# Wider border corrections and fused steps in a test-time-training scan, and two narrow products turned into wide ones

**Trace summary.** The page is one execution under the profiler, slowest core; times in us unless marked ns, Lnnn a source line. Parts: engine busy times, 40 slices in busy tenths (PEclk is TensorE's granted clock), DMA queues, the critical chain, the costliest instruction groups (busy, mean ns, idle before and its releaser), DMA issues. The chain is left out here.

```text
span 5400.7 us, 96783 instructions
## 1 busy us (share of the span) xinstructions
PE 4143.5 (77%) x29723; PEld 2657.6 (49%) x29724; DVE 3395.7 (63%) x9279; ACT 2374.2 (44%) x7030; POOL 1514.7 (28%) x1411
## 2 busy tenths in 40 slices
PE   5999993233332118994999999999978799999787
PEld 2444443223332116773555555555548455555576
DVE  5777768878787657884222333334445599999843
ACT  2555554455455436771111344421100477777532
POOL 4555531111111104441771000036621022222200
PEclk9999995555556558996999999999975799999855
DMA  3555553444544425763542333335543233333331
GB/s 112 193 192 189 188 174 87 89 96 93 94 100 95 95 64 185 220 192 97 156 129 76 89 92 91 90 100 150 140 120 117 84 111 113 110 110 110 113 92 59
DMA packets 658375, 648.76 MB, mean 120 GB/s; under 512 B 134268, under 2 KB 602560, under 8 KB 656064
## 3 DMA queue, kind: packets, MB, share of 16 engines
q1 hardware_dynamic: 621248, 569.83, 36.8%
q0 software_dynamic: 36864, 75.55, 5.0%
HBM read 346.54 MB, written 286.06 MB: 117 GB/s over the span
## 5 line engine op out<-in xcount | busy, mean ns | idle before, releaser
L810 PE MATMUL p_bank<-ttt_hist,p_mkc 4*8 4x64 f32 (+14 forms) x11520 | 346.8, 286 | 766.2 <-DMA ttt_hist<-p_gout 737.6
L810 PEld LDWEIGHTS p_bank<-ttt_hist,p_mkc 4*8 4x8 f32 (+14 forms) x11520 | 334.1, 112 | 779.2 <-DMA ttt_hist<-p_gout 692.9
L1709 DVE TENSOR_TENSOR p_hid<-p_sil,p_bank 128x512 f32<-128x512 f32 x192 | 132.0, 687 | 588.4 <-PE p_bank L1806 556.4
L1650 POOL DMA_INDIRECT ttt_hist<-s_ys,moe_idx x256 | 244.7, 956 | 855.9 <-DMA s_ys<-ttt_hist 698.9
L1661 ACT ACTIVATE p_sil<-p_bank 128x512 f32<-128x512 f32 x192 | 114.6, 597 | 743.1 <-PE p_bank L1797 743.1
L752 POOL TENSOR_TENSOR p_rstd<-p_varb,p_half 128x3 f32<-128x3 f32 x128 | 155.0, 1211 | 1011.3 <-ACT p_varb L765 1011.3
L2250 POOL TENSOR_TENSOR p_rs<-p_ms,p_half 128x1 f32<-128x1 f32 x128 | 231.7, 1810 | 632.9 <-DVE p_ms L2412 632.9
L2374 DVE SCALAR_TENSOR_TENSOR p_u<-p_pad,p_cw,p_u 128x512 f32<-128x512 f32 x480 | 347.5, 747 | 14.0 <-ACT p_u L2271 10.5
L1772 DVE COPY ttt_hist<-p_bank 128x384 f32<-128x384 f32 x136 | 75.9, 558 | 383.2 <-PE p_bank L1823 383.2
L1806 PEld LDWEIGHTS p_bank<-p_wdn,p_hid 128*128 128x128 f32 x1536 | 244.4, 189 | 142.5 <-issue 120.5
L1806 PE MATMUL p_bank<-p_wdn,p_hid 128*128 128x192 f32 x1536 | 299.9, 339 | 0.0
(11 more groups left out here) (417 smaller groups left out, 11310.0 us busy)
## 6 DMA issues: line engine op xcount, KB each, us to landing
p_row<-s_da SPq DMA_DIRECT2D x128, 384.0 KB, 3.5
p_h<-s_h SPq DMA_DIRECT2D x96, 384.0 KB, 3.7
s_h<-p_h SPq DMA_DIRECT2D x96, 384.0 KB, 2.9
s_xs<-p_zeros SPq DMA_DIRECT2D x16, 1632.0 KB, 13.4
ttt_hist<-s_xs SPq DMA_DIRECT2D x136, 192.0 KB, 2.4
s_ys<-ttt_hist SPq DMA_DIRECT2D x136, 192.0 KB, 2.0
s_zc<-p_zc SPq DMA_DIRECT2D x128, 192.0 KB, 1.9
s_qz<-p_qz SPq DMA_DIRECT2D x128, 192.0 KB, 2.0
```

Source lines behind the costliest of these rows:

```text
L810: last = nc.tensor.matmul(bk[o + kk // 2][32 * r:32 * r + C2, col:col + HD], mkc[0:k, q, b, at:at + C2], hist[0:k, q * CB + b, h * HD:(h + ...
L1650: nc.gpsimd.indirect_dma_start(out=found[i % 2][:, (2 * x + k) * GB + j, :], out_offset=None, in_=s.ys, in_offset=at(k, b)).then_inc(fetch ...
```

**Timings so far.**

- median of 3 runs: 5424.69 us (5423.35 to 5425.28)
- profiled execution: time, span: 5402.51 us, 5400.7 us
- scan, first to last use of `push`: 824.2 to 1977.7 us of the span
- `mamba_steps`, first load to last store: 3988.7 to 4235.5 us
- `feed_forward`, first logits to the end: 5136.7 to 5400.7 us
- TensorE busy, whole span: 4143.5 us (77%)
- VectorE busy, whole span: 3395.7 us (63%)
- ScalarE busy, whole span: 2374.2 us (44%)

**Reference program.**

```python
# layer 0, attention: a scan over the 128 tokens, for 128 sequences and 3 heads of 64
def step(carry, ins):
    W, bb = carry
    q, k, v, e = ins
    Z = jnp.einsum('bhd,bhde->bhe', k, W) + bb[:, :, 0, :]
    g = _ln_l2_grad(Z, v - k, ttt_g, ttt_b)      # gradient through a layer norm over 64
    e4 = e[:, :, None, None]
    Wn = W - e4 * (k[..., :, None] * g[..., None, :])
    bn = bb - e4 * g[:, :, None, :]
    ...
# layer 1, attention (Mamba-2): the step widths, 6 heads
zxbcdt = jnp.einsum('bld,ed->ble', u, in_proj_w)  # u = layernorm(h)
dt = jax.nn.softplus(dt + dt_bias)                # the last 6 of the 1030 outputs
# layer 1, feed-forward: a decision tree of 21 nodes
all_logits = jnp.einsum('bsd,nd->bsn', inputs, weights_in)   # inputs = layernorm(h)
```

**Change tried.** In the scan, a correction uses all 16 columns of a weight block in place of 8, and the copy out picks the half that is wanted. The product and the subtraction at a step's head become one operation per head with a scalar from a negated weight (`minus`, made by ScalarE); product and last subtraction at its tail become one per head too, and the shift is subtracted before. Stores of gradients are counted on two semaphores. `mamba_steps` takes the form of `feed_forward`: 8 turns of 16 over three pipeline steps, the normalising on ScalarE, the columns split between ScalarE and VectorE. In both, the weights are padded to 32 columns and held, 512 tokens stream, and the product is copied and transposed back. The result's store in `feed_forward` is cut in four.

```diff
 ttt_scan, TensorE:
-                            col, at = kk % 2 * D + h * HD, h * C + c % 2 * C2
-                            last = nc.tensor.matmul(bk[o + kk // 2][32 * r:32 * r + C2, col:col + HD],
-                                                    mkc[0:k, q, b, at:at + C2], hist[0:k, q * CB + b, h * HD:(h + 1) * HD],
+                            col = kk % 2 * D + h * HD
+                            last = nc.tensor.matmul(bk[o + kk // 2][32 * r:32 * r + C, col:col + HD],
+                                                    mkc[0:k, q, b, h * C:(h + 1) * C], hist[0:k, q * CB + b, h * HD:(h + 1) * HD],
 ttt_scan, SyncE:
-                                 cev[32 * r:32 * r + C2, x, :, :]).then_inc(corr_out[x], 16)
+                                 cev[32 * r + c % 2 * C2:32 * r + c % 2 * C2 + C2, x, :, :]).then_inc(corr_out[x], 16)
...
-                if t % (C2 - LATE) == 0:
-                    sp.wait_ge(hist_in, 16 * t + CREDIT)
                 sp.wait_ge(g_ready, t + 1 + CREDIT)
-                sp.dma_start(hist[t:t + 1, :, :], gout[:, t % C2, :]).then_inc(hist_in, 16)
+                sp.dma_start(hist[t:t + 1, :, :], gout[:, t % C2, :]).then_inc(hist_in[t % C2 // LATE], 16)
 ttt_scan, ScalarE:
+                if j == 0:
...
+                    nc.scalar.activation(minus[:, 0:C2 - 1, :], steps.rearrange("b (s x) -> b s x", x=H * C + 1)[:, :, 0:(H - 1) * C + 1:C],
+                                         ACT.Copy, scale=-1.0).then_inc(negated, 1)
 ttt_scan, VectorE:
-                        at = k.mark(tt(heads(near), wide(w[:, :, j]), heads(before), ALU.mult))
                         if j == 0:
                             dve.wait_ge(corr_in, 16 * NQ * c + CREDIT)
-                            at = k.mark(tt(z, z, corr[:, 0, :], ALU.subtract))
-                        k.need(at)
-                        tt(z, z, near, ALU.subtract).then_inc(z_ready, 1)
+                            k.need(k.mark(tt(z, z, corr[:, 0, :], ALU.subtract)))
+                        dve.wait_ge(negated, 2 * c + (1 if j else 0) + CREDIT)
+                        for h in range(H):
+                            last = stt(out=z[:, part(h)], in0=before[:, part(h)], scalar=minus[:, j - 1 if j else C2 - 1, h:h + 1], in1=z[:, part(h)],
+                                       op0=ALU.mult, op1=ALU.add)
+                        last.then_inc(z_ready, 1)
...
+                    dve.wait_ge(shift_ready, t + 1 + CREDIT)
+                    evened = k.mark(tt(even[:, :], even[:, :], shift[:, :], ALU.subtract))
                     dve.wait_ge(centred_ready, t + 1 + CREDIT)
-                    k.need(alpha)
-                    pushed = k.mark(tt(heads(push[:, :]), heads(centred[:, :]), wide(tilt[:, :]), ALU.mult))
-                    k.need(pushed)
-                    evened = k.mark(tt(even[:, :], even[:, :], push[:, :], ALU.subtract))
-                    dve.wait_ge(shift_ready, t + 1 + CREDIT)
                     k.need(evened)
...
-                    tt(g, even[:, :], shift[:, :], ALU.subtract).then_inc(g_ready, 1)
+                    for h in range(H):
+                        last = stt(out=g[:, part(h)], in0=centred[:, part(h)], scalar=tilt[:, h:h + 1], in1=even[:, part(h)], op0=ALU.mult, op1=ALU.add)
+                    last.then_inc(g_ready, 1)
 mamba_steps, TensorE (feed_forward has the same with win and lgb):
-                for j in range(WB):
-                    out = bk[4][:, NH * j:NH * (j + 1)]
-                    nc.tensor.matmul(out, xt0[:, w.p, j * T:(j + 1) * T], wi0[:, DI + CD:NP], start=True, stop=False)
-                    last = nc.tensor.matmul(out, xt1[:, w.p, j * T:(j + 1) * T], wi1[0:DH, DI + CD:NP], start=False, stop=True)
+            def products(t, u):
...
+                out = lambda x: dtbk[NPAD * (2 * u + x):NPAD * (2 * u + x) + NPAD, :]
+                for x in range(2):
+                    nc.tensor.matmul(out(x), wdt[:, x, :], xt[:, t % 2, 4 * u:4 * u + 4, x, :], start=True, stop=False)
+                for x in range(2):
+                    to = slice(DH * x, DH * x + DH)
+                    last = nc.tensor.matmul(out(x), wdt[to, 2, :], xt[to, t % 2, 4 * u:4 * u + 4, 2, :], start=False, stop=True)
                 last.then_inc(dt_done, 1)
+            def flip_steps(t):
+                pe.wait_ge(df_ready, t + 1 + CREDIT)
+                for i in range(4):
+                    last = nc.tensor.transpose(dtbk[:, T * i:T * (i + 1)], df[:, i, :], ident[:, :])
+                last.then_inc(dt_flipped, 1)
+            def turn(now, one, two):
+                if one is not None:
+                    flip(one, 0)
+                    flip(one, 1)
+                if two is not None:
+                    flip_steps(two)
+                if one is not None:
+                    for p in range(PAIRS):
+                        if p + 2 < PAIRS:
+                            flip(one, p + 2)
+                        if p in (4, 7):
+                            products(one, p // 5)
 mamba_steps, ScalarE and VectorE:
+            def normalise(t, p):
...
+                for j in (2 * p, 2 * p + 1):
+                    last = nc.scalar.activation(xn[:, j, :], h[:, t % SBUF_TURNS, j, :], ACT.Identity, scale=rs[:, t % 2, j:j + 1], bias=shift[:, t % 2, j:j + 1])
+                last.then_inc(xn_ready, 1)
...
+                nc.vector.tensor_copy(xt[:, t % 2, p, :, :].rearrange("p k t -> p (k t)"), cols[p % 2][:, 0:3 * T]).then_inc(cols_v, 1)
```

More of the change, by code:

```diff
@@ L644, in ttt_scan @@
         prod = sb("prod", [B, 3, D])
-        near = prod[:, 1, :]
-        even, push, shift = sb("even", [B, D]), sb("push", [B, D]), sb("shift", [B, D])
+        even, shift = sb("even", [B, D]), sb("shift", [B, D])
+        minus = sb("minus", [B, C2, H])
         sums, squares, varb, inv, rstd = sb("sums", [B, 3, H]), sb("squares", [B, H]), sb("varb", [B, H]), sb("inv", [B, H]), sb("rstd", [B, H])
@@ L656, in ttt_scan @@
         caught, evacuated = sem("caught"), sem("evacuated")
-        corr_in, hist_in = sem("corr_in"), sem("hist_in")
+        corr_in = sem("corr_in")
+        hist_in = [sem(f"hist_in_{x}") for x in range(2)]
         corr_out = [sem(f"corr_out_{x}") for x in range(2)]
@@ L676, in loads_of, with weights @@
             return 32 * (c // 2 + 1) + (0 if c % 2 else 16 * (c // 2))
+        def weights(c, j):
+            if j > 0:
+                return mkb[:, c % 2, j - 1, :, cols(c)]
+            return mkb[:, 1 - c % 2, C2 - 1, :, cols(c)] if c % 2 else mkn[:, LATE - 1, :, cols(c)]
         @block.sync
@@ L779, in variance @@
                 last.then_inc(shift_ready, 1)
+                if j == 0:
+                    at = c % 2 * C2 + 1
+                    steps = mkb[:, p, :, :, :].rearrange("b s h t -> b (s h t)")[:, at:at + (C2 - 1) * (H * C + 1)]
+                    nc.scalar.activation(minus[:, 0:C2 - 1, :], steps.rearrange("b (s x) -> b s x", x=H * C + 1)[:, :, 0:(H - 1) * C + 1:C],
+                                         ACT.Copy, scale=-1.0).then_inc(negated, 1)
                 if c + 1 < NC2 and j in (5, 6):
                     evict(c + 1, 2 * (j - 5) + 1)
+                if c + 1 < NC2 and j == 6:
+                    act.wait_ge(zc_in[1 - p], loads_of(c + 1) + CREDIT)
+                    nc.scalar.activation(minus[:, C2 - 1, :], weights(c + 1, 0)[:, :, 0], ACT.Copy, scale=-1.0).then_inc(negated, 1)
             def evict(c, q):
@@ L1882 @@
 A_LEAST = -110.0
[L1883 to L1907, removed]
+SBUF_TURNS = 3
+FB = 16
+NF = B // FB
+PAIRS = FB // 2
+NPAD = 32
 def mamba_steps(nc, a, s, keep):
@@ L1931, in mamba_steps, with turns @@
         block = m.block()
+        EVENS = PAIRS // 2
+        def turns(turn):
+            for k in range(NF + 2):
+                turn(*(t if 0 <= t < NF else None for t in (k, k - 1, k - 2)))
         @block.sync
         def _(sp):
-            full = NPT - 1
[L1936 to L1939, removed]
@@ L1940, in _, with load, store @@
-            assert len(loads) == 6
+            def load(t):
+                p = t % SBUF_TURNS
+                if t >= SBUF_TURNS:
+                    sp.wait_ge(xn_ready, PAIRS * (t - SBUF_TURNS + 1) + CREDIT)
+                for u in range(2):
+                    sp.dma_start(h[:, p, 8 * u:8 * u + 8, :], s.h[FB * t + 8 * u:FB * t + 8 * u + 8, :, :].rearrange("b t d -> t b d")).then_inc(h_in[p][u], 16)
+            def store(t):
+                p = t % 2
+                sp.wait_ge(cols_a, EVENS * (t + 1) + CREDIT)
+                sp.wait_ge(cols_v, EVENS * (t + 1) + CREDIT)
+                of_batches = s.xt[4 * t:4 * t + 4, :, :].rearrange("g d (p x n) -> d g p x n", p=2, x=2)
+                for x, k, lo, at, n in ((0, 0, 0, 0, 128), (1, 1, 0, DH, 128), (0, 2, 0, DL, DH), (1, 2, DH, 0, DH)):
+                    for y in range(2):
+                        sp.dma_start(of_batches[at:at + n, :, y, x, :], xt[lo:lo + n, p, y::2, k, :]).then_inc(xt_stored[p], 16)
@@ new lines, in turn @@
```

(151 more changed lines are left out.)

187 lines of the change are left out of this document (83 added, 104 removed).

**After the run.** Change in run time: -3.7%.

The kernel took 5218.39 us (median of 4 runs, 5209.26 to 5220.7) against 5424.02 us before: a ratio of 0.9628, interval 0.961 to 0.9645, 205.6 us less. That lies inside the range 5175 to 5335 us and 42 us under the 5260 us that were named. The profiled execution took 5209.26 us, with a span of 5207.2 us.

The account below looks back on a forecast made before the run. TensorE was taken to pace the scan's border corrections, and narrow products with 128-column weight loads both later stages. Fused steps 35, columns 20, steps 55 and logits 55 make 165 us off 5424.7: 5260 us, range 5175 to 5335.

Parts of the forecast that it names:

- The direction: Whole kernel: faster, with a chance of 0.94; same 0.01, slower 0.05.
- what bounded the two later stages: Steps and logits: narrow products of 6 or 21 columns with 128-column weight loads, 146 and 154 us of TensorE time.
- The size of that term: Steps and logits: wide products save 6 us a turn, 48 us a stage; 55 us counted for each stage.
- the price of the wide form: Steps and logits: 16 records of 512 columns per 16 sequences, about 12 us against 19, plus four transposes of 0.3 us.
- The steps' stage gains from losing its waits between engines: `mamba_steps`: also loses waits between engines, but fills and drains two turns; within the 55 us for the stage.
- Fused steps in the scan, 35 us: Scan: fusing tail and next head saves 0.5 to 0.6 us a step, four steps in 16 chunks, 35 us.
- TensorE sets the pace: Scan, border corrections to next chunk's first step: TensorE limits; inside those 34 us fused steps buy little.
- the other four steps: Scan: about four steps in which VectorE runs without a pause, each 0.5 to 0.6 us shorter when fused.
- 16 columns raise the clock, 20 us: Scan corrections: if wider weights raise the clock earlier, five or six chunks save some 6 us each; half counted, 20 us.
- The feared way to slower: Scan: loading 16 columns paces TensorE, corrections grow from 25 to 45 us in 15 chunks; kernel 5580 us, slower 0.05.

**Why the prediction was right, and where it was not.**

The main cause is the wide products. Held as 32-column weights under 512 streamed tokens, the step widths in `mamba_steps` and the logits in `feed_forward` take 85.7 us of TensorE instead of 299.8. With the narrow products alone put back the kernel took 5378.4 us against 5218.4, so 160 of the 205.6 us hang on the form of these products.

- **The direction, and what bounded the two later stages: right.** The prediction said that the narrow products with their 128-column weight loads bound both. With them put back in the new order of work, the steps' stage went from 179.5 to 240.9 us and the logits' from 152.9 to 259.5, against 252.6 and 264.6 before. TensorE sets the length of both after the change too: with every wide product done twice it was busy for 54.8 us more and the kernel took 54 us more.
- **The size of that term: too small, 55 us for each stage where 73 and 112 came.** The step that failed is the price of the wide form, 12 us a turn of 16 sequences, taken from full-width records of 0.48 us, doubled for half clock and lowered for those of half height. It measured 5.4 us. Two things were missing. Neighbouring products of one height with different output rows overlap: four records took 1.92 us at 1.2 GHz and 1.05 at 2.4 GHz, and when only their order was changed so that the overlap was lost, two records took 1.05 us, at half height too, and the kernel 5280.2 us. And the granted clock, 0.50-0.54 before, rose to 0.8 in the logits' stage and to 0.65 in the steps'. In the logits' stage this shortened transposes (53.4 to 44.3 us) and output products (27.9 to 18.4 us) whose work is unchanged; with the narrow products back they took 52.9 and 27.8 us.
- **The steps' stage gains from losing its waits between engines: little, as far as was measured.** Three turns in flight and the normalising on ScalarE gave 12 us there with narrow products, the new order 5 us in the logits' stage, both by single traces. Before the change TensorE was busy for 186.0 of 220 us within the steps' stage, so little waiting was left to remove. What the new order is worth to the wide products was not measured.
- **Fused steps in the scan, 35 us: wrong.** The prediction sized three 64-wide operations at 0.55 us; they take 0.68, so a step without waits is shorter by 0.28 to 0.35 us and not by 0.5 to 0.6. And even that is given back: with the steps unfused the kernel took 5222.6 us, with a scan of 1130.0 us against 1128.2 fused. The gain turned into waits for ScalarE's shift (59.0 to 93.1 us) and for the border corrections that TensorE makes from stored gradients (38.4 to 53.0 us), less 17 us of waits for the variance. The prediction had said that TensorE sets the pace from the border corrections to the next chunk's first step. Its mistake was to count the other four steps as gain.
- **16 columns raise the clock, 20 us: wrong.** The clock rose with the same chunk's corrections at 8 and at 16 columns, and a chunk took 24.6 us at 8 and 25.4 to 25.9 at 16. The sum was loose as well: half of five or six chunks at 6 us each is 15 to 18 us. The feared way to slower, in which loading 16 columns stretches a chunk's corrections to 45 us, did not come either.
- **What the prediction left without a price: the split store counts.** Of the scan's three parts that were taken out one by one, they are the only one whose removal made the scan longer by more than 2 us. With one count for the stores of gradients and its wait at every fourth step put back, the scan took 1161.5 us instead of 1128 to 1139 and the kernel 5245.2. The engine that issues the transfers, SyncE, then waits 80.7 us for stores to land, and the corrections start up to 2.7 us later in a chunk. That is about as much as the whole 25 us that the scan gained.

Added up, 160 us for the wide products, 27 for the counts, 12 and 5 for the new order make 204 of 205.6 us, with nothing measurable from fusing and from the columns. That this meets so closely is luck. The last two are differences of single traces, and stages with the same code differ by 6 and 3 us from trace to trace; by the stages the wide products are worth 168 us; each part was taken out alone, so what they share is not known; and the output's store in four pieces was not taken apart from the new order. It was also partly luck that the total came within 42 us of the forecast: 30 us too much for the scan, whose gain came from a part without a price, covered some of the 75 us too little for the two stages.

One more thing stays open. Between the scan and the steps the code is the same, but that part took 2013.8 us in the one trace of before and 2024 to 2028 us in all traces after it. The profiled execution of before was 21 us under its median, so it may be that execution or a cost of the change.

**What to carry to other kernels.**

For a product with few output columns and many rows, try the few columns as the held weights and the rows streamed; here it paid even though the result has to be copied and transposed back. Then put products of the same height with different output rows next to each other so that they overlap. Before fusing operations on an engine, look at whether the next long wait in the same loop will take up the saving: here VectorE gained about 0.35 us in each of four steps and lost it in the sixth and at the next chunk's start. A wait in the queue that issues transfers can delay what stands behind it, not only the transfer that it guards: 80.7 us of such waits went with a scan some 22 to 33 us longer. Such waits deserve a line in the sum as much as those of the busy engines. And to see whether an engine still sets the pace, double some of its work: here, with the wide products done twice, nearly all of TensorE's added time came back as kernel time, although it was busy for only 65% of the two stages.

**What the runs showed of the hardware.**

- Two products with 32-column weights, different output rows and the same height ran in the time of one (four records in 1.05 us). Where neighbours shared their output rows, or had different rows but also different heights, they ran one after the other (two records in 1.05 us).
- In the logits' stage narrow products kept TensorE busy for 86% of a stretch in which the granted clock was 0.53; with the wide ones it was busy for 73% and the clock 0.8. In the scan 768 correction records ran for 25.38 us without a gap at a granted clock of 0.50.
- Twice the weight columns cost about 4% in the corrections: 768 records in 25.6 us against 24.6 at 1.2 GHz, in the mean of eleven chunks.
- Three operations of 64 elements with a scalar from memory took 0.68 us on VectorE, one of 192 elements 0.36.
